# Two expert blocks moved ahead of the last routing, with a third expert weight buffer: cross-attention, mixture of experts and a transformer block on one Trainium2 core

## The chip, the cores and the metric

The kernel runs on one core of a Trainium2 chip. The metric is the device time of one execution in microseconds (us). Five engines each run their own program in order: TensorE (PE in the profile; its weight loads are PEld), VectorE (DVE), ScalarE (ACT), GpSimd (POOL) and SyncE (SP), which here only issues transfers. They meet through semaphores: an instruction waits until a counter has a value, and raises another when it is done. [...]

## What is computed

The input `x` is 16 sequences of 128 tokens of 256 numbers. Four layers follow, each added to `x`: cross-attention to a context, a feed-forward layer with a shared part and 16 routed experts, cross-attention again, and a block of its own with causal attention, layer norms and 8 experts. The end of that block is where the change is:

```
logits = h2 @ Wr + br
topv = jax.lax.top_k(logits, TOP_K)[0]
kmask = logits >= topv[..., -1:]
w = jax.nn.softmax(jnp.where(kmask, logits, -jnp.inf), axis=-1)
mid = jax.nn.gelu(jnp.einsum('bsd,edf->bsef', h2, e_w1) + e_b1, approximate=False)
eo = jnp.einsum('bsef,efd->bsed', mid, e_w2) + e_b2
moe = jnp.einsum('bse,bsed->bsd', w, eo)
return moe + a
```

Each of the 2048 tokens goes to its two best experts of eight (more where logits tie); an expert is 256 to 1024 to 256, all in float32.

## The kernel before

Tokens are handled in 16 tiles of 128 (one sequence each). The three attention stages are called layers 0, 1 and 2; `attention(layer)` runs one `step` for each tile, and the step of tile b also carries the end of tiles b - 1 to b - 4 (residual, second layer norm, logits of the router). After the last step a `finish` completes the last tiles.

**Routing of layer 2.** It runs in three batches: tiles 0 to 7, 8 to 11 and 12 to 15 (line 343). For each, DVE picks the two best experts in a chain of small dependent instructions (`choose`, line 1178), PE counts by small matmuls how many earlier tokens chose the same expert (`rank`, line 1725), DVE turns that into a slot number (`place`, line 1237), and POOL scatters the token rows to `xg_d`, a buffer in the device's memory that has 2304 rows for each expert, with two indirect transfers for each tile (`dispatch`, line 715). Batch 0 is chosen and placed during steps 12 and 13 and scattered, 16 transfers, after the steps of tiles 13, 14 and 15 (line 348). Batch 1 follows in `finish`, batch 2 after it. `count_blocks` and `table` (lines 1250 and 1273) then turn the totals into a list of blocks of 256 slots: an expert has as many as its count needs, the last of them of 128 slots where that is enough. SP writes zeros behind the last row of every expert (`zero_tail`, line 390) before a block is read.

**The expert blocks.** For every block, SP loads 256 rows from `xg_d` (line 523), PE turns them (line 1881), ACT scales them (line 981), and eight pieces of the hidden layer follow: PE's two matmuls of the first weight (line 1957), ACT's Gelu (line 1025), PE's matmuls of the second weight (line 1966), which add up in one PSUM bank. DVE adds the second bias (line 1561) and multiplies by the token's weight; POOL adds the rows to the output in memory by two indirect transfers (line 775). The output was first filled with the attention's sums: SP stores them tile by tile (line 510). PE's program order is written by hand; experts run in the order 0 to 7, in a loop over pairs.

**The weights of an expert** are 2.2 MB: `w1`, `w2` and a bias row, three transfers of `load1` (lines 369 to 372). There are two buffers. Experts 0 and 1 are loaded by POOL during steps 2 and 4 of layer 2; expert e + 2 is loaded by POOL once the last block of expert e is scattered (line 779).

**PE between attention and experts.** While DVE routes batch 2 and POOL scatters, PE has nothing of use to do and runs matmuls whose results nobody reads (`keep_busy`, lines 1949 and 1952): 24 before the last `rank` and 88 after it.

## Time and profile before

| | |
|---|---|
| runs shown, us | 1030.71, 1025.52, 1028.68; median 1028.68 |
| the profiled execution: its own time | 1021.86 us |
| its span, first to last instruction | 1020.2 us |
| busy: PE, PEld, DVE, ACT, POOL | 92%, 73%, 54%, 56%, 44% of the span |
| mean granted clock of TensorE | 0.975 of full speed |
| memory read and written | 51.39 MB and 36.66 MB |

A timeline row gives the start, the duration, the engine, the line of the kernel, the instruction, what it writes and reads (the names of tiles without their buffer numbers) and how many were merged; in brackets stands the idle time of the engine just before and who ended it. Tiles that lie in shared storage go by its name: `room` is the block's token rows, their turned form and the block's output; `bank` is PSUM. A float32 matmul of the program is two records of PE.

### The profile page before, as it was taken

How to read it: one execution, taken by the hardware profiler on the slowest of the kernel's cores; microseconds unless marked ns; L12 is line 12 of the kernel's file. 1: busy time of each engine (PE TensorE's matmuls, PEld its weight loads, DVE VectorE, ACT ScalarE, POOL GpSimd, SP SyncE). 2: the span in 40 equal slices, each digit the busy share in tenths (PEclk: the TensorE clock that was granted, in tenths of full speed). 3: DMA queues.
4: the chain of work that ended last, by engine and by line, in shares of the span. 5: the costliest groups of instructions: out<-in, count | busy, mean ns of one | idle time of the engine just before them, and what ended most of it. 6: DMA issues, size and time to landing. Idle time of an engine off the chain costs nothing.

```text
span 1020.2 us, 23239 instructions
## 1 busy us (share of the span) xinstructions
PE 937.7 (92%) x6842; PEld 739.8 (73%) x6843; DVE 553.6 (54%) x1418; ACT 568.1 (56%) x2254; POOL 444.0 (44%) x823
## 2 busy tenths in 40 slices
PE   6999999797998899999999999969769999999995
PEld 5788877555775677777777777744658888888884
DVE  3778887774444798888778788865001110101111
ACT  5787877412321777777778888750324443534443
POOL 4443335563332566776454334466223223333232
PEclk9999999799999999999999999979879999999998
DMA  6622131175771111110023000026155224343321
GB/s 213 183 68 78 51 125 43 48 256 171 238 228 62 49 47 33 42 36 17 2 89 105 12 10 16 32 82 173 42 186 126 37 37 115 50 112 66 96 37 26
DMA packets 70197, 87.68 MB, mean 86 GB/s; under 512 B 12804, under 2 KB 61132, under 8 KB 70124
## 3 DMA queue, kind: packets, MB, share of 16 engines
q0 software_dynamic: 17744, 41.20, 14.9%
q1 hardware_dynamic: 44064, 37.67, 12.5%
q10 hardware_dynamic: 8316, 7.91, 2.5%
q8 instruction: 37, 0.61, 0.3%
q14 instruction: 36, 0.29, 0.1%
HBM read 51.39 MB, written 36.66 MB: 86 GB/s over the span
## 4 chain that ended last, share of the span: by engine, by line
PE 70%; DVE 8%; ACT 7%; issue 6%; POOL 5%; DMA 3%; POOLq 0%; ACTq 0%; DVEq 0%; SPq 0%
PE bank L1957 12%; PE bank L1966 12%; PE bank L1650 6%; PE bank L1664 6%; ACT Pr L873 5%; PE bank L1694 4%; PE bank L1627 4%; PE bank L1635 4%; PE bank L1678 4%; POOL xg_d L720 3%; PE bank L1861 2%; PE bank L1620 2%; PE bank L1901 2%; PE bank L1881 2%; PE bank L1913 2%
## 5 line engine op out<-in xcount | busy, mean ns | idle before, releaser
L873 ACT ACTIVATE Pr<-bank,negm 128x128 f32<-128x128 f32 x768 | 274.1, 385 | 43.8 <-DVE negm L1070 39.3
L873 ACT ACTIVATION_READ_ACCUMULATOR Pr<-bank,negm 128x1 f32 x768 | 171.7, 224 | 0.0
L1957 PE MATMUL bank<-room,w 128*128 128x256 f32 (+1 forms) x672 | 156.2, 361 | 14.3 <-issue 11.2
L1561 DVE TENSOR_TENSOR room<-bank,b_cur 128x512 f32<-128x512 f32 x21 | 14.5, 691 | 263.3 <-PE bank L1966 243.2
L1957 PEld LDWEIGHTS bank<-room,w 128*128 128x128 f32 x672 | 122.6, 195 | 32.5 <-issue 12.8
L1070 DVE TENSOR_REDUCE negm<-bank 128x4 f32<-128x512 f32 x192 | 130.8, 683 | 26.9 <-PE bank L1650 12.8
L1077 DVE COPY PT<-bank 128x512 f32<-128x512 f32 x192 | 130.2, 678 | 15.5 <-PE bank L1664 9.0
L1664 PE MATMUL bank<-ident,Pr 128*128 128x128 f32 x768 | 114.8, 278 | 10.4 <-ACT Pr L873 10.3
L578 POOL TENSOR_TENSOR note<-eps 128x1 f32<-128x1 f32 x92 | 19.8, 215 | 213.1 <-DVE room L1566 149.0
L1650 PE MATMUL bank<-room,Qt 32*128 32x256 f32 x768 | 108.7, 400 | 2.6 <-DVE PT L1077 2.5
L1664 PEld LDWEIGHTS bank<-ident,Pr 128*128 128x128 f32 x768 | 89.3, 142 | 28.9 <-ACT Pr L873 16.7
L1025 ACT ACTIVATE PT<-bank,b_cur 128x256 f32<-128x256 f32 (+1 forms) x84 | 37.7, 448 | 93.9 <-PE bank L1957 93.9
L720 POOL DMA_INDIRECT xg_d<-xn_all,slot_x x64 | 62.8, 981 | 43.0 <-DVE slot_x L1243 25.3
L1966 PE MATMUL bank<-w,Pr 128*128 128x256 f32 x296 | 79.0, 384 | 1.5 <-ACT Pr L1025 1.5
L1650 PEld LDWEIGHTS bank<-room,Qt 32*128 32x128 f32 x768 | 65.6, 184 | 20.2 <-issue 7.9
L594 POOL TENSOR_TENSOR var_eps<-mv,eps 128x1 f32<-128x1 f32 x48 | 9.1, 189 | 158.0 <-DVE mv L1047 158.0
L621 POOL TENSOR_TENSOR room<-Kt,pairmask 128x256 f32<-128x256 f32 x96 | 57.6, 620 | 44.4 <-ACT Kt L853 44.4
L775 POOL DMA_INDIRECT out<-room,tok_i x42 | 66.6, 1586 | 19.2 <-issue 19.2
L1966 PE MATMUL bank<-w,PT 128*128 128x256 f32 x296 | 74.3, 380 | 0.0
L1025 ACT ACTIVATE Pr<-bank,b_cur 128x256 f32<-128x256 f32 (+1 forms) x84 | 37.1, 448 | 64.2 <-PE bank L1957 64.1
L1678 PE MATMUL bank<-PT,Vpad 128*32 128x128 f32 x1536 | 62.6, 281 | 4.8 <-DVE PT L1077 4.8
L1678 PEld LDWEIGHTS bank<-PT,Vpad 128*32 128x32 f32 x1536 | 36.5, 110 | 37.7 <-issue 23.4
(279 smaller groups left out, 1766.2 us busy)
## 6 DMA issues: line engine op xcount, KB each, us to landing
w<-in_L_ffn_e_w POOLq DMA_DIRECT2D x16, 1024.0 KB, 7.5
yg_d<-zeros SPq DMA_DIRECT2D x32, 256.0 KB, 2.5
XL<-xg_d SPq DMA_DIRECT2D x23, 256.0 KB, 3.3
room<-xg_d SPq DMA_DIRECT2D x22, 265.0 KB, 2.8
yg_d<-XL ACTq DMA_DIRECT2D x22, 256.0 KB, 3.2
ctx<-in_ctx SPq DMA_DIRECT2D x32, 128.0 KB, 2.1
xg_d<-zeros SPq DMA_DIRECT2D x8, 265.0 KB, 4.4
xg_d<-zeros SPq DMA_DIRECT2D x8, 256.0 KB, 3.5
```

The lines of the kernel that those rows point to most:

```text
L621: pool.tensor_tensor(Kbd[p][:, c, :, :], Kt[p][:, c, :].unsqueeze(1).broadcast_to([P, 2, P]), pairmask[:, :].unsqueeze(2).broadcast_to([P, ...
L720: pool.indirect_dma_start(xg_d[phase][:, :], row_of(slot_x[phase][:, b, r:r + 1]), xn_all[:, b, 0:(D, ROW)[phase]], None).then_inc(s_scat[ ...
L775: pool.indirect_dma_start(out_rows[:, :], row_of(tok_i[:, h:h + 1]), ysb[:, h, :], None, bounds_check=NT - 1, oob_is_err=False, compute_op ...
L873: i = act.activation(Pr[g % 2][:, j, :], ps_S[g][:, P * j:P * j + P], ACT.Exp, bias=negm[g][:, j:j + 1], accum_out=sums[p][:, h:h + 1])
L1025: act.activation(hid[f % 4][:, 0:n], ps_h[f % 4][:, 0:n], ACT.Gelu, bias=b1_cur[p][:, f:f + 1]).then_inc(s_bact[1], 1)
L1070: dve.tensor_reduce(negm[g][:, :], ps_S[g][:, :].rearrange("p (h k) -> p h k", h=HG), AX_X, ALU.max, negate=True).then_inc(s_max, 1)
L1077: dve.tensor_copy(PT[g % 2][:, :, :].rearrange("p h k -> p (h k)"), ps_S[g][:, :]).then_inc(s_PT, 1)
L1650: i = pe.matmul(ps_S[g][:, BT * c:BT * c + BT], Qt[p][rows, c, :], Kbd[p][rows, c, :, :].rearrange("p h k -> p (h k)"), start=(c == 0), st ...
L1664: i = pe.transpose(ps_S[g][:, P * j:P * j + P], Pr[g % 2][:, j, :], ident[:, :])
L1678: i = pe.matmul(ps_OR[rows, P * half:P * half + P], Vpad[p][:, head(g, j), :], PT[g % 2][:, j, :], start=(e == 0), stop=(e == 1))
L1957: m = pe.matmul(ps_h[f % 4][:, 0:n], w1[p][:, c, P * f:P * f + P], xgT[:, c, 0:n], start=(c == 0), stop=(c == DC - 1))
L1966: m = pe.matmul(ps_y[:, D * h:D * h + D], hid[f % 4][:, P * h:P * h + P], w2[p][:, f, :], start=(f == 0 and h == 0), stop=(f == FC - 1), s ...
```

## The change

After batch 0 of layer 2 is ranked, the kernel finds the two experts with the most tokens so far. The first 256 slots of each are run as blocks 0 and 1, on PE in the middle of the routing of the last tiles; later blocks start behind them (`taken_n`). The weights of these two experts are no longer loaded early, since they are known only then: SP loads them into buffers 0 and 1, writes zeros behind the rows of the two experts, and loads the rows of the two blocks. A third buffer lies on `XL`, the residual stream of layer 2, which is free once the last sums are made. Expert e uses buffer (e + 2) mod 3; SP loads experts 0, 1 and 2, POOL the others, three ahead. POOL scatters batch 1 only when both early blocks have been read, since zeros and tokens share rows. Ties are scattered in two parts. PE's matmuls without a reader go away in layer 2. ACT, DVE, POOL and PE run the experts as eight written-out sections in place of a loop.

The diff, cut to its core (`add_bias` and `weigh` are the two halves of the old `outputs`, `gelu1` is the body of the old loop on ACT, and `add_block` that of POOL's `expert`; `block_tokens`, `hidden1` and `down1` move with their bodies almost as they were; `first_place` and `first_expert` load a register from `first_i`):

```diff
+WB = 3
+NR = 2
...
+w1.append(XL[:, 0:NB // 2, :].rearrange("p b d -> p (b d)").rearrange("p (c f) -> p c f", c=DC))
+w2.append(XL[:, NB // 2:NB, :])
...
-    def block_loads1():
-        for b in range(NB - 1):
+    def store_sums(lo, hi):
+        for b in range(lo, hi):
             sp.wait_ge(s_again, b + 1)
             sp.dma_start(out_rows[P * b:P * b + P, :], X[:, b, :]).then_inc(s_base, 16)
+    def block_loads1():
+        def load(r, k):
+            sp.wait_ge(s_xgT[1], k)
+            sp.wait_ge(s_meta, k)
+            sp.dma_start(xg[:, :, 0:ROW], xg_d[1][bass.ds(r, BT), :].rearrange("(h p) d -> p h d", p=P)).then_inc(s_xg[1], 16)
+        store_sums(0, NB - 5)
+        sp.wait_ge(s_first_i, 1)
+        for i in range(NR):
+            load1(sp, i, first_expert(sp, i), s_wP)
+        for i in range(NR):
+            r = first_place(sp, 2 * NR + i)
+            sp.dma_start(xg_d[1][bass.ds(r, BT), :].rearrange("(h p) d -> p h d", p=P), zeros[:, :, :]).then_inc(s_early, 16)
+        store_sums(NB - 5, NB - 2)
+        sp.wait_ge(s_early, 16 * NR)
+        sp.wait_ge(s_scat[1], 32 * BATCH[0][1])
+        sp.wait_ge(s_tie_end, 1)
+        sp.wait_ge(s_S, NG * 3 * NB)
+        r = first_place(sp, NR)
+        sp.dma_start(xg[:, :, 0:ROW], xg_d[1][bass.ds(r, BT), :].rearrange("(h p) d -> p h d", p=P)).then_inc(s_xg[1], 16)
+        store_sums(NB - 2, NB - 1)
+        load(first_place(sp, NR + 1), 1)
+        sp.wait_ge(s_again, NB)
+        sp.wait_ge(s_xl, 3 * NB)
+        load1(sp, home_of(0), 0, s_wP)
         sp.wait_ge(s_behind[1], 1)
         for e in range(E1):
             zero_tail(sp, 1, e)
+        sp.wait_ge(s_yb, 1)
+        load1(sp, home_of(1), 1, s_wP)
         sp.wait_ge(s_tab[1], 1)
         n = all_blocks(sp, 1)
+        r = first_row(1, 0)
         sp.wait_ge(s_zero[1], 16 * E1)
         sp.wait_ge(s_scat[1], 32 * NB)
-        sp.wait_ge(s_tie_end, 1)
-        def load(r, k):
-            sp.wait_ge(s_xgT[1], k + 1)
-            wait(sp, s_meta, k)
-            sp.dma_start(xg[:, :, 0:ROW], xg_d[1][bass.ds(r, BT), :].rearrange("(h p) d -> p h d", p=P)).then_inc(s_xg[1], 16)
-        load(0, 0)
+        sp.wait_ge(s_tie_end, 2)
+        load(r, NR)
+        sp.wait_ge(s_yb, NR)
+        load1(sp, home_of(2), 2, s_wP)
         with sp.Fori(1, n) as k:
-            load(first_row(1, k), k)
-        load(0, n)
+            load(first_row(1, k), k + NR)
+        load(0, n + NR)
...
-            if layer == 2 and b in (2, 4):
-                load1(pool, b // 2 - 1, b // 2 - 1)
...
+        if layer == 2:
+            pool.wait_ge(s_first_i, 1)
+            n = pool.value_load(first_i[0:1, 3 * NR:3 * NR + 1], min_val=0, max_val=NT * E1)
+            dispatch_ties(0, n, 0, BATCH[0][1])
...
+                pool.wait_ge(s_xg[1], 16 * NR)
+                stand(14)
             dispatch(layer // 2, 1, range(*BATCH[1]))
...
+        for k in range(NR):
+            add_block(k)
...
+            if e + WB < E1:
+                load1(pool, home_of(e + WB), e + WB, s_wB)
...
+                if i == 1 and layer == 2:
+                    block_tokens(1, 0)
+                    act.wait_ge(s_b1, 1)
+                if i == 2 and layer == 2:
+                    for f in range(2):
+                        gelu1(0, 0, f, BT, 2)
...
+    for f in range(2, FC):
+        gelu1(0, 0, f, BT, 2)
+        if f == 5:
+            route_exp(1, 2)
+    block_tokens(1, 1)
+    hidden1(1, 1, BT)
...
+    def note_seen():
+        plan(dve.tensor_copy(seen[:, :], ps_rank[0][:, 8 * E1:10 * E1]))
...
+        for i in range(NR):
+            plan(dve.tensor_reduce(top_n[:, i:i + 1], rest, AX_X, ALU.max))
+            plan(dve.tensor_tensor(cand_n[:, :], rest, top_n[:, i:i + 1].broadcast_to([P, E1]), ALU.is_equal))
+            yield
+            plan(dve.scalar_tensor_tensor(cand_n[:, :], cand_n[:, :], -BIG, io, ALU.mult, ALU.add))
+            plan(dve.tensor_reduce(top_e[:, i:i + 1], cand_n[:, :], AX_X, ALU.min))
+            yield
+            plan(dve.tensor_tensor(fullest[i][:, :], cand_n[:, :], top_e[:, i:i + 1].broadcast_to([P, E1]), ALU.is_equal))
+            if i < NR - 1:
+                plan(dve.scalar_tensor_tensor(rest_n[:, :], fullest[i][:, :], -BIG, rest, ALU.mult, ALU.add))
+                rest = rest_n[:, :]
+            yield
+        e, r, z = (first_f[:, NR * i:NR * i + NR] for i in range(3))
+        plan(dve.tensor_scalar(e, top_e[:, :], BIG, None, ALU.add))
+        plan(dve.tensor_scalar(r, e, float(CAP), None, ALU.mult))
+        yield
+        plan(dve.tensor_tensor(z, r, top_n[:, :], ALU.add))
+        plan(dve.tensor_reduce(first_f[:, 3 * NR:3 * NR + 1], seen[:, E1:2 * E1], AX_X, ALU.add))
+        yield
+        dve.tensor_copy(first_i[:, 0:3 * NR + 1], first_f[:, 0:3 * NR + 1]).then_inc(s_first_i, 1)
+        plan(dve.tensor_tensor(taken_n[:, :], fullest[0][:, :], fullest[1][:, :], ALU.add))
+        plan(dve.tensor_scalar(cand_n[:, :], seen[:, 0:E1], float(BT), None, ALU.min))
+        yield
+        plan(dve.tensor_tensor(taken_n[:, :], taken_n[:, :], cand_n[:, :], ALU.mult))
+        dve.wait_ge(s_first_i, 1)
+        for i in range(NR):
+            biases(first_expert(dve, i), i)
+    def biases(e, p):
+        dve.tensor_scalar(b1_cur[p][:, :], vec[:, bass.ds(ROW_E + FC * e, FC)], 1.0, None, ALU.mult).then_inc(s_b1, 1)
...
+    e_first = [first_expert(dve, i) for i in range(NR)]
+    add_bias(0, 0)
+    weigh(e_first[0], 0)
+    biases(0, 0)
     count_blocks(1)
     table(1, ps_tot[:, 32:32 + E1])
+    add_bias(1, 1)
+    weigh(e_first[1], 1)
...
+        if phase == 1 and batch == 0:
+            for t in range(hi):
+                pe.matmul(ps[:, hi * n:hi * n + n], ones_b[:, :], picked[1][:, 1 + t, :], start=(t == 0), stop=(t == hi - 1))
+            for t in range(hi):
+                pe.matmul(ps[:, hi * n + n:hi * n + 2 * n], ones_b[:, :], tied[:, t, :], start=(t == 0), stop=(t == hi - 1))
...
+    def finish_round(phase, t):
+        block_tokens(1, 0)
+        turn_last(phase, 2, t)
+        pe.wait_ge(s_wP[0], 48)
+        pe.wait_ge(s_xgTe[1], 1)
+        pe.wait_ge(s_lge, 2 * NB - 2)
+        hidden1(0, 0, 0, BT, 2)
+        logits(phase, NB - 2, 0, ps_FL[2])
+        hidden1(0, 0, 1, BT, 2)
+        down1(0, 0, 0, BT)
+        turn_last(phase, 3, t)
+        hidden1(0, 0, 2, BT, 2)
+        down1(0, 0, 1, BT)
+        logits(phase, NB - 1, 1, ps_FL[3])
+        rank(phase, 1)
+        for f in range(3, 7):
+            hidden1(0, 0, f, BT, 2)
+            down1(0, 0, f - 1, BT)
+        rank(phase, 2)
+        totals(phase)
+        hidden1(0, 0, 7, BT, 2)
+        block_tokens(1, 1)
+        down1(0, 0, 6, BT)
+        down1(0, 0, 7, BT)
+        pe.wait_ge(s_wP[1], 48)
+        pe.wait_ge(s_xgTe[1], 2)
...
-    keep_busy(ps_A, 24)
-    rank(1, 2)
-    totals(1)
-    keep_busy(ps_A, 88)
...
+    pe.wait_ge(s_lge, 2 * NB)
+    for f in range(FC):
+        hidden1(1, 1, f, BT)
+        if f:
+            down1(1, 1, f - 1, BT)
+    down1(1, 1, FC - 1, BT)
...
-    block_tokens(1, 0)
-    with pe.Fori(0, E1 // 2) as i:
-        for p in range(2):
-            pe.wait_ge(s_wB[p], 48 * i + 48)
-            k0, full, half = sizes_of(pe, 1, 2 * i + p)
-            with pe.If(full > 0):
-                with pe.Fori(0, full) as j:
-                    block1(p, k0 + j, BT)
-            with pe.If(half > 0):
-                block1(p, k0 + full, P)
...
+    block_tokens(1, NR)
+    for e in range(E1):
+        p = home_of(e)
+        if e < WB:
+            pe.wait_ge(s_wP[p], 96 if e else 48)
+        else:
+            pe.wait_ge(s_wB[p], 48 * (e // WB))
+        k0, full, half = sizes_of(pe, 1, e)
+        with pe.If(full > 0):
+            with pe.Fori(0, full) as j:
+                block1(p, k0 + j, BT)
+        with pe.If(half > 0):
+            block1(p, k0 + full, P)
```

## Rows read from the trace of the kernel before

**Rows 1.** Busy time in three stretches: us, busy per engine, TensorE clock, DMA share, GB/s.
```profile
677.00:681.00 4.00, 0.00 (x0) 0.00 (x0) 0.70 (x1) 0.00 (x0) 3.42 (x6) 0.68 0.28 102
743.00:749.00 6.00, 0.00 (x0) 0.00 (x0) 0.17 (x1) 0.10 (x1) 5.00 (x6) 0.52 0.74 242
765.00:1001.00 236.00, 232.16 (x1135) 202.92 (x1134) 23.27 (x57) 104.24 (x208) 74.06 (x114) 1.00 0.33 73
```

**Rows 2.** Chain of waits in order of time, 640 to 830 us: start, us, what.
```profile
711.60 4.58 DMA xg_d<-xn_all,slot_x
716.24 2.90 DMA room<-xg_d
...
739.17 9.42 DMA b_cur<-in_L_ffn_e_b
...
795.42 1.73 PE bank L1957 x8
...
809.67 1.73 PE bank L1957 x8
```

**Rows 3.** Timeline of PE, 655 to 765 us: start, us, instruction, idle before.
```profile
685.65 1.02 PE L1721 MATMUL bank<-wr,xfT 128*128 128x8 f32 x4 [0.90 <-ACT xfT L845]
...
689.35 6.68 PE L1582 MATMUL bank<-causal,ident_b 128*128 128x512 bf16 x24
...
696.27 0.54 PE L1740 MATMUL bank<-picked,ones_b 128*128 128x8 bf16 x16
...
697.12 19.15 PE L1582 MATMUL bank<-causal,ident_b 128*128 128x512 bf16 x88
...
719.28 1.00 PE L1881 MATMUL bank<-ident,room 128*128 128x128 f32 x4 [3.01 <-DMA room<-xg_d]
721.45 2.08 PE L1957 MATMUL bank<-room,w 128*128 128x128 f32 x8 [1.17 <-ACT room L981]
...
750.01 3.71 PE L1957 MATMUL bank<-room,w 128*128 128x256 f32 x8 [8.99 <-issue]
```

**Rows 4.** Timeline of DVE, 670 to 681 us.
```profile
672.21 0.68 DVE L1077 COPY PT<-bank 128x512 f32<-128x512 f32 x1
...
680.30 0.82 DVE L1127 TENSOR_SCALAR xf<-XL,mv,rstd 128x256 f32<-128x256 f32 x1 [3.73 <-POOL rstd L614]
```

**Rows 5.** DMA issues: KB each, median us to landing (the last: window 741 to 743).
```profile
b_cur<-in_L_ffn_e_b POOLq DMA_DIRECT2D x8, 128.0 KB, 8.2
...
ctx<-in_ctx SPq DMA_DIRECT2D x32, 128.0 KB, 2.1
...
xg_d<-zeros SPq DMA_DIRECT2D x8, 265.0 KB, 4.4
...
room<-xg_d SPq DMA_DIRECT2D x1, 265.0 KB, 7.4
```

**Rows 6.** Busy time in two stretches near the start, with many loads on SP's queue.
```profile
20.00:24.00 4.00, 2.75 (x20) 2.15 (x18) 2.95 (x5) 3.75 (x20) 1.23 (x2) 1.00 1.09 364
...
16.50:26.00 9.50, 8.09 (x72) 6.13 (x73) 6.09 (x12) 7.62 (x38) 2.11 (x4) 1.00 0.90 284
```

**Rows 7.** Timeline of SP's queue: the eight zero writes.
```profile
699.58 9.78 SPq L393 DMA_DIRECT2D xg_d<-zeros  x8
```

**Rows 8.** Timeline of ACT, first expert block.
```profile
722.16 1.28 ACT L1025 ACT_TABLE_LOAD   x1 [0.67 <-issue]
```

**Rows 9.** Timeline of POOL: first late dispatch, then expert weight loads.
```profile
692.05 1.03 POOL L720 DMA_INDIRECT xg_d<-xn_all,slot_x  x1 [5.69 <-DVE slot_x L1243]
...
772.33 1.35 POOL L370 DMA_DIRECT2D w<-in_L_ffn_e_w  x1
...
857.84 1.37 POOL L370 DMA_DIRECT2D w<-in_L_ffn_e_w  x1
...
896.07 1.40 POOL L370 DMA_DIRECT2D w<-in_L_ffn_e_w  x1
...
939.09 1.35 POOL L370 DMA_DIRECT2D w<-in_L_ffn_e_w  x1
```

**Rows 10.** The page's costliest groups: the bias addition of DVE.
```profile
L1561 DVE TENSOR_TENSOR room<-bank,b_cur 128x512 f32<-128x512 f32 x21 | 14.5, 691 | 263.3 <-PE bank L1966 243.2
```

More of the change, by code:

```diff
@@ L103, in build @@
         br_all = sb("br_all", [P, E1])
-        b2_cur = [sb(f"b2_cur{i}", [P, D]) for i in range(2)]
+        b2_cur = [sb(f"b2_cur{i}", [P, D]) for i in range(WB)]
         zeros = sb("zeros", [P, 2, ROW])
@@ L167, in build @@
         pad = sb("pad", [P, 2])
+        seen = sb("seen", [P, 2 * E1])
+        rest_n = sb("rest_n", [P, E1])
+        cand_n = sb("cand_n", [P, E1])
+        fullest = [sb(f"fullest{i}", [P, E1]) for i in range(NR)]
+        top_n = sb("top_n", [P, NR])
+        top_e = sb("top_e", [P, NR])
+        taken_n = sb("taken_n", [P, E1])
+        first_f = sb("first_f", [P, 8])
+        first_i = sb("first_i", [P, 8], I32)
         pw = room[0][:, 0, :, :].rearrange("p h (k e) -> p (h k) e", e=E0)
@@ L292, in build @@
         s_acc = sem("s_acc")
-        s_wB = [sem(f"s_wB{i}") for i in range(2)]
+        s_wB = [sem(f"s_wB{i}") for i in range(WB)]
         s_b1 = sem("s_b1")
@@ L759, in combine, with add_block @@
                 pool.wait_ge(s_base, 16 * (NB - 1))
-                def expert(e, p, more):
+                def add_block(k):
+                    pool.wait_ge(s_meta, k + 1)
+                    pool.wait_ge(s_sum, 32 * k + 16)
+                    stand(9)
+                    for h in range(2):
+                        pool.tensor_copy(tok_i[:, h:h + 1], meta[:, bass.ds(k, 1), h, E1:E1 + 1].rearrange("p o w -> p (o w)")).then_inc(s_tok, 1)
+                    pool.wait_ge(s_tok, 2 * k + 2)
+                    pool.wait_ge(s_yo[1], k + 1)
+                    stand(10)
+                    for h in range(2):
+                        pool.indirect_dma_start(out_rows[:, :], row_of(tok_i[:, h:h + 1]), ysb[:, h, :], None,
+                                                bounds_check=NT - 1, oob_is_err=False,
+                                                compute_op=ALU.add).then_inc(s_sum, 16)
@@ L781, in combine @@
-                with pool.Fori(0, E1 // 2 - 1) as i:
-                    for p in range(2):
-                        expert(2 * i + p, p, True)
-                for p in range(2):
-                    expert(E1 - 2 + p, p, False)
+                        add_block(k0 + j)
+                    if e + WB < E1:
+                        load1(pool, home_of(e + WB), e + WB, s_wB)
                 n = all_blocks(pool, 1)
-                pool.wait_ge(s_sum, 32 * n + 16)
+                pool.wait_ge(s_sum, 32 * n + 32 * NR + 16)
@@ L1275, in table @@
                 n = NE[phase]
[L1276 removed]
+                c, nb, st = cnt[:, n * phase:n * phase + n], nblk[:, 0:n], first[:, 0:n]
                 nk = 4 * E0
@@ L1320, in step @@
                     places = routes and b == ROUTE_A + 1
+                    plans = layer == 2 and isinstance(b, int) and b > ROUTE_A + 1
                     def route(pieces):
+                        for _ in range(1 if plans else 0):
+                            next(firsts, None)
                         for _ in range(pieces if routes else 0):
@@ L1411, in attention @@
                     step(b, b % 2, b // 2 + 1)
+                for _ in firsts if layer == 2 else ():
+                    pass
                 if layer != 1:
@@ L1541, in _, with add_bias, weigh @@
             place(1, 2)
+            def add_bias(home, k):
+                dve.wait_ge(s_by[1], k + 1)
+                wait(dve, s_sum, 32 * k + 16 if not isinstance(k, int) or k else 0)
+                dve.tensor_tensor(ysb[:, :, :], ps_y[:, :].rearrange("p (h d) -> p h d", h=2),
+                                  b2_cur[home][:, :].unsqueeze(1).broadcast_to([P, 2, D]), ALU.add).then_inc(s_yb, 1)
+                dve.wait_ge(s_yb, k + 1)
+                dve.wait_ge(s_meta, k + 1)
+            def weigh(e, k):
+                for h in range(2):
+                    i = dve.tensor_scalar(ysb[:, h, :], ysb[:, h, :],
+                                          meta[:, bass.ds(k, 1), h, bass.ds(e, 1)].rearrange("p o w -> p (o w)"), None, ALU.mult)
+                i.then_inc(s_yo[1], 1)
@@ L1570, in _ @@
-            dve.wait_ge(s_vec, 1)
-            biases(0, 0)
-            with dve.Fori(0, E1 // 2) as i:
-                for p in range(2):
-                    outputs(2 * i + p, p)
+                    add_bias(home_of(e), k0 + j)
+                    weigh(e, k0 + j)
         @block.tensor
```

213 lines of the change are left out of this document (105 added, 108 removed).

## The prediction

> **What bounds the kernel now.** I read the stages first [rows 1]. From 765 to 1001 us PE works for 232.2 of 236 us at full clock: there only fewer or shorter matmuls help. In the seam before that, from the last attention step to the first steady block, it does not: nothing from 677 to 681, nothing from 743 to 749, and in both the granted clock falls to the lower of its two levels (0.52 is almost all 1.2 GHz). Then I read the chain of waits through the seam [rows 2]: POOL's last scatter lands after 4.58, the first block's rows take 2.90, and later the weights of expert 2 take 9.42. So the seam is bound by routing, then by scatters, then once by weights. The steady blocks start at 795.42 and 809.67, 14.25 apart: that is what one full block costs.
>
> PE's timeline shows what it does there [rows 3]. Logits of tile 14 run at 685.65, matmuls without a reader from 689.35 and again from 697.12, the first rows come at 719.14, the first hidden piece runs at 721.45. That one is 128 columns wide, and the one at 750.01 has 256: experts 0 and 1 have half a block each, so expert 1 is over before the weights of expert 2 are there, and PE stands 8.99. Nothing else in the seam is PE's own limit.
>
> **What the change takes away.** Two full blocks leave the steady part: 2 x 14.25 = 28.5. Expert 2 then starts warm: its first eight records took 3.71 against 1.73 in a steady block, so 2.0 more. The wait for its weights goes if they come in time. The gain is less whatever the seam grows by. I take the start of expert 2, 750.01, as the mark and follow the new order to it.
>
> **When the early experts are known.** Counting them adds 16 small matmuls to the first rank; 16 such took 0.54 [rows 3], and one DVE copy. All later scatters of batch 0 queue behind that place, so I add 0.6 to everything after. DVE ended its last step at 672.9 [rows 4]. Of the 18 small planning instructions (I count 0.2 each) ten lie in steps 14 and 15, where DVE waits for others, and five more and a conversion run before the experts' numbers are out: 674.6. The rest and two register loads take about 3 us; their cover is DVE's wait of 3.73 for POOL at 680.30 [rows 4]. Without that cover they would cost 3.
>
> **The first transfers.** All of them go on SP's queue: two experts' weights (4.46 MB), zeros behind the two experts (0.54 MB), then, after a wait for the zeros, the rows of block A. POOL loses its six early issues, which were under attention and cost nothing. On POOL's queue the bias row of an expert, 128 KB issued behind 2 MB of weights, lands after 8.2, while 128 KB alone take 2.1, and the rows of one block issued while weights ran on another queue took 7.4 [rows 5]. So I hold the zeros back until the weights are through. The Trainium skill, page "DMA: Bandwidth & Descriptors", section "Queues, rings and completion order", says that each DMA engine consumes one queue's descriptors in ring order and that a semaphore's increment lands only after every earlier write of that engine, across queues. The trace agrees (8.2 and 7.4).
>
> The rate: loads on SP's queue ran at 284 GB/s over 9.5 us and at 364 over 4 [rows 6]; one expert in 9.42 is 237 [rows 2]. I take 284, the longest stretch on this queue. SP's first issue is at 675.8 (one register load and issue, 1.2, as 9.78 for eight [rows 7]); 5.0 MB take 17.6 and the landing 2.1: 695.5. Another 1.2 and 2.9: the rows are there at **699.6** (fast end 695.7, slow end 703.1). The same page's fit, 2.0 us and 436 GB/s, would by an estimate land the weights some 6 us earlier; the measured 9.42 of one expert is above that fit.
>
> **What stands behind it on PE.** Block A's transposes come ahead of the turns and logits of tiles 14 and 15 and of both remaining ranks. Before, these ran at 685.65 to 697. Now PE waits from about 686 to 699.6 at the low clock, and the routing of the last tiles waits with it. Then: 2.3 from rows to the first hidden piece; 14.25 for block A; 4.8 for the turns, logits, ranks and totals between (685.65 to 689.35, and 696.03 to 697.12); 2.0 for the low clock. Two more ScalarE table loads (1.28 each [rows 8]) lie beside PE's work, one of them before the first Gelu. Block A ends at 723.0. Bounds: the low clock costs 2.0 to 6.8, the second if it lasts until the next rank (three hidden and two output pieces of 0.86, two turns and two logits, 6.8 of work, at half speed).
>
> POOL's new wait for both early rows has all 16 late scatters behind it, but the second rows come at about 706, and batch 1 is placed only at about 712. The scatters then run from 712 to 733, 20 us after 692.05 [rows 9], and land at 735. They are the next to be late.
>
> **The second wait.** DVE adds block A's bias (0.69 [rows 10]), weighs it and loads a bias before it counts the blocks: 724.9. SP's eight zero writes start 1.2 later and take 9.8 [rows 7], the last lands after 4.4 [rows 5]: 740.0. In between SP issues the weights of expert 1, and the rows of the next block come behind them: 2.2 MB at 284 from 737.5, then the rows, 747.5; with a shared queue, 740.0 + 7.4, the same. Block B began at 723.0 and ended at 737.3, so PE stands ten us at the low clock here. First hidden piece of expert 0 at 749.8, against 721.45. Experts 0 and 1 took 19.6 without the wait (721.45 to 750.01, less 8.99). Their weights, and those of expert 2, issued after block B's output at about 745, land before they are needed. Expert 2 starts at 769.4.
>
> The new table instructions (four, under 1 us) are hidden by the zero writes; without that cover they cost their time. From the fourth expert on weights come three experts ahead; before, no such wait shows after 765 [rows 1], so I count nothing. The written-out sections replace loop returns: nothing.
>
> **The sum.** 769.4 - 750.0 = +19.4; less 28.5, less 2.0: **-11.1 us**. The profiled execution took 1021.86 with a span of 1020.2, so it would take 1010.8. The median of the runs is 1028.68, 6.8 above it; I carry the difference over: **1017.6**. The ends of the rate, at both waits, and of the low clock, not all of one sign at once, give -17 to -5: 1011.7 to 1023.7. A measurement of this kernel tells about 0.5%, 5.1 us, from no change.
>
> **Rivals.**
> *No hold-back.* If zeros and rows pass the weights, block A's rows come at 689.3 (zeros issued at 680.8, 4.4, 1.2, 2.9), 10.3 earlier, and the second rows land 2.9 after their issue, not 7.4: -26, 1002.7. For it: SP's queue is another one than the one I read 8.2 from. Against: 7.4 was taken across queues.
>
> *The clock stays low through block A.* It is made of pieces with waits between, and the matmuls that kept PE busy are gone. All up to the last rank at half speed is 15.6 more, 2.0 of it counted: +2.5, 1031.2. Against: after 750.01 PE was back at full clock within one block. The Trainium skill, page "TensorE: Matmul & The Clock Gate", section "Part 1: The HAM clock gate (the "warmup" mystery)", says that the throttled state is the default and activity releases it; by that rule broken work risks this.
>
> *Block A's rows come late (slower).* Place: the transposes ahead of tile 14 on PE. Price: each us of lateness goes to the end, since logits, ranks, scatters and counts all queue behind. It decides from 710.7, when the gain is used up, and costs over 0.5% from 715.8; at 718 it is +7.3, 1036.0. That needs the 5.0 MB to move at 174 GB/s (break-even) or 139. For it: scatters and stores share the engines. Against: the slowest row is 237.
>
> *The second expert isn't full.* If it has under 256 slots in tiles 0 to 7, no full block leaves it: +3.2, 1031.8. Weight loads follow the end of experts: 772.33 to 857.84 is six blocks for expert 3, and 896.07 to 939.09 three for expert 5 [rows 9]; half of three is enough, so this is unlikely.
>
> **Chances.** Forecast 0.57, no hold-back 0.11: faster 0.68. Low clock 0.11 and second expert 0.06: within 0.5%, 0.17. Late rows 0.15: slower. The forecast's own range, 1011.7 to 1023.7, has to take in cases of both signs: up to 1034 it holds the low clock, the second expert and about half of the late rows; down to 1008 it holds the fast end. Left out are the no hold-back case and the rest of the late rows, about 0.19.
>
> **What would show it.** Right: block A's transposes near 700 with PE idle and the clock low before them; zeros landing just after the weights; batch 1's first scatter near 712; the zero writes after block A's output; a second idle stretch of PE near 737 to 749 ended by block rows; 19 blocks in the steady part. Wrong, if block A starts before 692 or after 708, if the second idle stretch is missing, if a wait for weights shows after expert 2, or if steady blocks are not 14.25.

## The result and the profile after

| | before | after |
|---|---|---|
| median of 8 runs, us | 1027.83 (1025.52 to 1030.71) | 1022.33 (1018.68 to 1027.32) |
| after over before | | 0.9954, 95% interval 0.9933 to 0.9975 |
| the profiled execution, its span, us | 1021.86, 1020.2 | 1018.68, 1016.7 |
| mean granted clock of TensorE | 0.975 | 0.962 |

The medians lie 5.5 us (0.54%) apart, half of the 11.1 that were predicted. The ratio of the runs, 0.9954, says 4.7 us (0.46%), and its interval reaches from 2.6 to 6.9. So the kernel became faster, by about the 0.5% given as what a measurement can tell from no change.

The stages of the changed kernel, in the view of busy time by stretch (us, busy time of each engine with its count, granted clock, DMA share, GB/s), answer to [rows 1]:

```profile
688.40:702.60 14.20, 0.00 (x1) 0.01 (x1) 2.58 (x12) 0.00 (x0) 1.43 (x3) 0.50 0.82 262
702.60:725.30 22.70, 21.97 (x145) 18.94 (x146) 8.68 (x48) 12.07 (x24) 7.10 (x9) 0.80 0.43 147
725.30:739.30 14.00, 14.00 (x65) 11.86 (x63) 7.80 (x31) 3.79 (x8) 9.56 (x11) 1.00 0.87 223
739.30:751.50 12.20, 0.05 (x2) 0.06 (x1) 0.00 (x0) 0.00 (x0) 3.87 (x6) 0.63 1.08 270
751.50:776.70 25.20, 21.15 (x109) 18.35 (x109) 3.31 (x9) 9.23 (x25) 10.33 (x18) 0.77 0.54 139
776.70:1001.00 224.30, 221.93 (x1095) 194.47 (x1096) 22.75 (x56) 78.55 (x182) 72.68 (x111) 1.00 0.35 84
```

Before, PE stood still for 8.99 us in one place for weights; now it stands for 14.2 us ahead of block A and 12.2 behind block B, and each time a stretch at a mixed clock follows (0.80, 0.77). The stretch from 776.70, where expert 2 starts, is as full as before. The chain of waits through the seam (start, us, what) says what each stop hung on; lines 388 to 390 are an expert's three transfers, 421 and 552 zero writes, 544 and 559 row loads:

```profile
683.82 4.22 SPq L390
...
690.33 8.51 DMA xg_d<-zeros
...
699.57 2.99 DMA room<-xg_d
...
736.69 8.08 DMA out<-X
...
748.18 4.36 DMA out<-room,tok_i
...
752.63 0.70 DVE room L1672
...
756.87 8.44 DMA room<-xg_d
...
776.67 1.99 PE bank L1891 x8
```

The first stop is the one foreseen: the last zeros land 8.51 after their issue, behind 4.46 MB of weights, then the rows take 2.99. Not foreseen is what comes before: SP stands 4.22 in the issue of a bias row, so that the zeros go out only from 689.14 on. The end of the chain was not foreseen either: the store of the last tile's sums (8.08) holds block A's scatter, the scatter holds DVE, and DVE's product holds SP, which then sends expert 2's weights ahead of the rows of the fourth block. PE's timeline shows that stop, in the middle of experts 0 and 1 (the first two rows are the start of the third block, the last is expert 2):

```profile
751.48 1.09 PE L1886 MATMUL bank<-ident,room 128*128 128x128 f32 x4 [12.15 <-DMA room<-xg_d]
753.67 2.08 PE L1891 MATMUL bank<-room,XL 128*128 128x128 f32 x8 [1.11 <-ACT room L964]
...
762.32 0.61 PE L1891 MATMUL bank<-room,XL 128*128 128x128 f32 x4
765.35 0.66 PE L1886 MATMUL bank<-ident,room 128*128 128x128 f32 x4 [2.42 <-DMA room<-xg_d]
765.84 1.39 PE L1900 MATMUL bank<-XL,PT 128*128 128x256 f32 x4
767.28 2.07 PE L1891 MATMUL bank<-room,w 128*128 128x128 f32 x8
...
776.67 1.99 PE L1891 MATMUL bank<-room,w 128*128 128x256 f32 x8 [0.47 <-ACT room L964]
```

SP's queue over the same time; its last issues of weights before the two row loads are the ones that count:

```profile
737.41 0.47 SPq L388 DMA_DIRECT2D w<-in_L_ffn_e_w  x1
...
738.69 4.09 SPq L390 DMA_DIRECT2D b_cur<-in_L_ffn_e_b  x1
745.29 0.38 SPq L544 DMA_DIRECT2D room<-xg_d  x1
753.35 0.37 SPq L388 DMA_DIRECT2D w<-in_L_ffn_e_w  x1
...
756.87 20.23 SPq L544 DMA_DIRECT2D room<-xg_d  x3
```

**A mark that both kernels have.** DVE normalises tile 13 at 680.30 before [rows 4]. After, the same instruction stands 4.1 later:

```profile
684.41 0.82 DVE L1191 TENSOR_SCALAR xf<-XL,mv,rstd 128x256 f32<-128x256 f32 x1 [1.06 <-POOL rstd L667]
```

The early blocks did not make that delay: for tile 0, ahead of all new work in layer 2, the same instruction is already 3.86 later (first line before, second after), and from there to tile 13, with the 16 small matmuls and the planning, come 0.25 more.

```profile
536.54 0.82 DVE L1127 TENSOR_SCALAR xf<-XL,mv,rstd 128x256 f32<-128x256 f32 x1
```

```profile
540.40 0.82 DVE L1191 TENSOR_SCALAR xf<-XL,mv,rstd 128x256 f32<-128x256 f32 x1
```

So I measure the change from this mark to the end of the span: 1020.2 - 680.30 = 339.9 before, 1016.7 - 684.41 = 332.3 after. I call that the stretch. It holds nearly all that the early blocks and the third buffer could touch, and it is 7.6 shorter.

### The profile page after: what moved, and what is told of

Same layout as the page of the kernel before. It is cut to its first block, busy times and chain, and to the rows that moved or that the text cites. A ratio compares the mean times of both kernels' runs of the same rounds, so it can differ in the third digit from the quotient of the medians.

```text
span 1016.7 us, 22894 instructions
## 1 busy us (share of the span) xinstructions
PE 916.6 (90%) x6745; PEld 732.5 (72%) x6746; DVE 557.0 (55%) x1441; ACT 546.0 (54%) x2235; POOL 437.2 (43%) x816
## 4 chain that ended last, share of the span: by engine, by line
PE 68%; DVE 8%; ACT 7%; issue 5%; DMA 5%; POOL 4%; SPq 1%; POOLq 0%; ACTq 0%; DVEq 0%
PE bank L1891 12%; PE bank L1900 11%; PE bank L1774 6%; PE bank L1788 6%; ACT Pr L928 5%; PE bank L1818 4%; PE bank L1751 4%; PE bank L1759 4%; PE bank L1802 4%; POOL xg_d L778 3%; PE bank L2075 2%; PE bank L1744 2%; PE bank L1886 2%; PE bank L2079 2%; PE bank L2087 2%
## 5 line engine op out<-in xcount | busy, mean ns | idle before, releaser
L1891 PE MATMUL bank<-room,w 128*128 128x256 f32 (+1 forms) x352 | 82.5, 363 | 2.7 <-ACT room L964 1.5
L1774 PEld LDWEIGHTS bank<-room,Qt 32*128 32x128 f32 x768 | 65.7, 184 | 20.6 <-issue 7.9
L1891 PE MATMUL bank<-room,XL 128*128 128x256 f32 (+1 forms) x320 | 76.0, 367 | 1.8 <-ACT room L964 1.1
L1891 PEld LDWEIGHTS bank<-room,w 128*128 128x128 f32 x352 | 64.2, 198 | 12.7 <-ACT room L964 3.5
L1891 PEld LDWEIGHTS bank<-room,XL 128*128 128x128 f32 x320 | 59.7, 198 | 10.3 <-ACT room L964 1.5
```

The lines of the kernel that those rows point to most:

```text
L1774: i = pe.matmul(ps_S[g][:, BT * c:BT * c + BT], Qt[p][rows, c, :], Kbd[p][rows, c, :, :].rearrange("p h k -> p (h k)"), start=(c == 0), st ...
L1891: m = pe.matmul(ps_h[f % ways][:, 0:n], w1[p][:, c, P * f:P * f + P], xgT[:, c, 0:n], start=(c == 0), stop=(c == DC - 1))
```

## The experiments

Sixteen runs. The stretch is each profiled execution's span less the start of the instruction above; the ratio is over the kernel before, run on the same chip. Three traces of the changed kernel have a stretch of 330.9 to 332.7, so a difference of less than 2 between single traces tells nothing.

| run | median, us | ratio, 95% interval | tile 13 at | stretch |
|---|---|---|---|---|
| changed kernel | 1022.33 | 0.9954 (0.9933 to 0.9975) | 684.41 | 332.3 |
| third_only | 1018.19 | 0.9929 (0.9906 to 0.9952) | 687.40 | 328.9 |
| rows_before_w2 | 1015.52 | 0.9915 (0.9885 to 0.9944) | 687.96 | 327.9 |
| rows_before_w1 | 1020.23 | 0.9954 (0.9932 to 0.9975) | 685.99 | 331.5 |
| a_first | 1013.90 | 0.9886 (0.9853 to 0.9919) | 689.83 | 323.2 |
| route_first | 1011.96 | 0.9866 (0.9833 to 0.9900) | 684.00 | 324.9 |
| late_all | 1012.54 | 0.9866 (0.9829 to 0.9903) | 691.40 | 323.7 |
| warm | 1017.92 | 0.9919 (0.9890 to 0.9949) | 686.18 | 329.3 |
| full_b | 1008.22 | 0.9814 (0.9783 to 0.9845) | 688.75 | 317.5 |
| full_c | 1006.02 | 0.9791 (0.9774 to 0.9808) | 688.16 | 320.1 |
| full_d | 996.61 | 0.9720 (0.9692 to 0.9747) | 683.40 | 308.7 |
| before, traces 2 and 3 | 1023.59, 1021.91 (one run each) | | 680.43, 680.55 | 341.6, 339.8 |
| changed, traces 2 and 3 | 1017.90, 1020.81 (one run each) | | 683.32, 688.01 | 332.7, 330.9 |
| before_pad, twice | 1027.42, 1026.60 (one run each) | | 685.93, 684.81 | 339.9, 340.2 |

**The third buffer alone.** In the kernel before, SP loads expert 2 into the third buffer; nothing runs early:

```diff
+                sp.wait_ge(s_again, NB)
+                sp.wait_ge(s_xl, 3 * NB)
+                load1(sp, 2, 2, s_wP)
                 sp.wait_ge(s_behind[1], 1)
...
-                        load1(pool, p, e + 2)
+                        load1(pool, e % 3, e + 3, s_wB)
```

> The kernel before with the third weight buffer alone (expert 2's weights issued by SP right after the last sums, the other weights three experts ahead, eight written-out expert sections; no early blocks). Theory (the buffer carries the gain, the early blocks as ordered give part of it back): PE's wait of 8.99 us before 750.01 goes and expert 2's first records run at full clock (another 2.0), so 9 to 11 us less than before: 1017 to 1019 us, ratio 0.989 to 0.991, less than the whole change's 1022.3. Rival (the wait for weights only hides another one, for the block's rows, or the weights are late again): 0 to 3 us less than before, 1025 to 1028.

Measured 1018.19, and the stretch is 11.0 shorter than the first trace of before. Expert 2 starts without the 8.99 and at full speed (1.99 for eight records, where before [rows 3] has 3.71):

```profile
748.59 1.99 PE L1958 MATMUL bank<-room,XL 128*128 128x256 f32 x8 [0.45 <-ACT room L984]
```

The buffer alone brings more than the whole change. The early blocks, in the order that the change gives them, cost 3.4 us (332.3 against 328.9; 2.0 to 3.8 by the three traces of the changed kernel).

**The fourth block's rows.**

```diff
                 load(r, NR)
+                load(first_row(1, 1), 1 + NR)
                 sp.wait_ge(s_yb, NR)
                 load1(sp, home_of(2), 2, s_wP)
-                with sp.Fori(1, n) as k:
+                with sp.Fori(2, n) as k:
```

> The changed kernel, but SP issues the rows of expert 1's block ahead of expert 2's weights. Theory (the rows come late because they queue behind 2.2 MB of weights): the rows land about 757 instead of 765.3, PE's gap of 4.4 us between expert 0 and expert 1 shrinks to under 1, so 3.4 to 4 us less than the changed kernel's 1022.3: 1018 to 1019. Rival (rows and weights share the DMA engines in any order, or expert 2's weights come late instead): within 1 us of 1022.3.

The stretch fell by 4.4 (3.0 to 4.8 against the three traces of the changed kernel), where the theory said 3.4 to 4. From the first hidden piece of expert 0 to the start of expert 2 it is 19.0 (756.64 to 775.61) instead of 23.0. The rows took 2.8 us from issue to landing, against 8.4 in the changed kernel, and PE no longer waits for them:

```profile
764.79 0.60 PE L1887 MATMUL bank<-ident,room 128*128 128x128 f32 x4
765.22 1.03 PE L1901 MATMUL bank<-XL,PT 128*128 128x256 f32 x4
767.14 1.15 PE L1892 MATMUL bank<-room,w 128*128 128x128 f32 x8 [0.89 <-ACT room L965]
```

The Trainium skill, page "DMA: Bandwidth & Descriptors", section "Queues, rings and completion order", says that each DMA engine consumes one queue's descriptors in ring order. The trace agrees (8.4 behind 2.2 MB, 2.8 ahead of them).

**The third block's rows.** `load1` of expert 1, with its wait for `s_yb`, moves behind `load(r, NR)`.

> The changed kernel, but SP issues the rows of expert 0's block (the third block) ahead of expert 1's weights. Theory (the rows wait for SP, which stands 4.1 us in the last weight issue, and then queue behind the weights): they are issued when the last zeros land, about 741.7 instead of 745.3, and land 3 to 4.4 later, at 745 to 746 instead of 751.4; PE's second idle stretch of 12.2 us shrinks to 6 or 7; 5 to 6 us less than the changed kernel: 1016.5 to 1017.5. Rival (the landing of the zeros or the shared DMA engines set it): rows land at 749 or later, 0 to 2 us less: 1020.5 to 1022.5.

The theory was right on the rows and wrong on the time. The rows came as it said (746.62 with tile 13 at 685.99 is 745.0 on the changed kernel's clock), PE's idle stretch fell to 6.85, and nothing was gained: 331.5. PE met the next two waits:

```profile
746.62 1.09 PE L1886 MATMUL bank<-ident,room 128*128 128x128 f32 x4 [6.85 <-DMA room<-xg_d]
748.82 2.08 PE L1891 MATMUL bank<-room,XL 128*128 128x128 f32 x8 [1.11 <-ACT room L964]
754.95 1.19 PE L1900 MATMUL bank<-XL,Pr 128*128 128x256 f32 x2 [4.05 <-DVE room L1672]
765.79 1.12 PE L1886 MATMUL bank<-ident,room 128*128 128x128 f32 x4 [3.57 <-DMA room<-xg_d]
```

The 4.05 is block B's output, which DVE can't take out of PSUM while block A's scatter reads the buffer; that scatter waited for the last tile's store and then took 7.60 to land, where it took 4.36 in the changed kernel. The 3.57 is the wait of the experiment above.

**All three waits at once.** Both moves above, and SP stores the last tile's sums:

```diff
-                sp.wait_ge(s_again, NB)
+                store_sums(NB - 1, NB)
...
-                pool.dma_start(out_rows[P * (NB - 1):P * NB, :], X[:, NB - 1, :]).then_inc(s_sum, 16)
-                pool.wait_ge(s_base, 16 * (NB - 1))
+                pool.wait_ge(s_base, 16 * NB)
```

> The changed kernel with the rows of the third and the fourth block ahead of the weights of experts 1 and 2 on SP's queue, and the last tile's sums stored by SP early, so that block A's scatter need not wait for that store. Theory (moving the rows alone brought nothing since PE then stood 4.05 us for DVE, which waited for block A's scatter, itself behind the store of the last tile that took 8 us, and 3.6 for the fourth block's rows): all three waits gone, 8 to 11 us less than the changed kernel from tile 13 on, 321 to 324; median 1011 to 1014. Rival (the scatters on POOL are slow by themselves and another wait follows): 4.4 or less, as for the rows of the fourth block alone, 328 or more.

323.7, 8.6 less than the changed kernel. The 4.05 and the 3.57 are gone from PE's timeline. That the rows of the third block alone gave nothing was thus no limit of the memory; three things were late together.

**Half the weights first.** The zeros and the fullest expert's weights come first, block A's rows next, then the second expert's weights:

```diff
-                for i in range(NR):
-                    load1(sp, i, first_expert(sp, i), s_wP)
...
+                load1(sp, 0, first_expert(sp, 0), s_wP)
                 store_sums(NB - 5, NB - 2)
...
                 store_sums(NB - 2, NB - 1)
+                load1(sp, 1, first_expert(sp, 1), s_wP)
                 load(first_place(sp, NR + 1), 1)
```

> The changed kernel, but SP issues the two early zero writes first, then the weights of the fullest expert alone, then block A's rows, and the second expert's weights after those. Theory (block A waits for 4.46 MB of which it needs half): its rows land at 691 to 695.5 instead of 702.6, everything behind it on PE moves with it, 7 to 11 us less than the changed kernel: 1011.5 to 1015.5. Rival (the seam is bound by what follows, the 16 late scatters or block B's weights, so that PE only waits later): 3 us less at most, 1019 to 1022.5, with a longer second idle stretch of PE.

323.2, 9.1 less. Block A starts 9.6 after tile 13, where it was 18.2, and the last scatter of batch 0 has become what holds its rows (687.93, 6.63 long):

```profile
687.93 6.63 DMA xg_d<-xn_all,slot_x
...
695.49 3.90 DMA room<-xg_d
```

**Routing ahead of block A.** PE, ACT and DVE finish the last tiles' routing, counts and table before block A:

```diff
-                block_tokens(1, 0)
-                turn_last(phase, 2, t)
...
+                for i in range(2, 4):
+                    turn_last(phase, i, t)
+                    logits(phase, NB - 4 + i, i % 2, ps_FL[i])
+                rank(phase, 1)
+                rank(phase, 2)
+                totals(phase)
+                block_tokens(1, 0)
```

> The changed kernel, but PE, ACT and DVE finish the routing of the last tiles (turns, logits, both ranks, totals, counts and table) before block A, inside the time in which PE waits for block A's rows. Measured from DVE's normalising of tile 13 to the end of the span, where the changed kernel takes 332.3 us and the kernel before 339.9. Theory (the late scatters, counts and zero writes are late because PE does their matmuls behind block A's rows): batch 1's first scatter moves from 716 to about 708, when block B's rows have been read, the zero writes move by 15 and end under the scatters, the third block's rows land at 736 to 738 instead of 751.4, before block B ends or just after, and PE's second idle stretch of 12 us goes, but for up to 4 us in which the second product waits for block A's scatter: 318 to 324, a median of 1008 to 1014. Rival (POOL's scatters set the third block in either order): under 4 us less than the changed kernel, 328.5 or more.

324.9, 7.4 less than the changed kernel, 0.9 short of the theory's range. The routing fits into PE's idle time: block A starts 18.8 after tile 13, as late as in the changed kernel (18.2). But the third block's rows were still 4.5 late, and DVE's 2.0 and the fourth block's 3.6 follow:

```profile
702.76 1.11 PE L1882 MATMUL bank<-ident,room 128*128 128x128 f32 x4 [2.30 <-DMA room<-xg_d]
740.14 1.08 PE L1882 MATMUL bank<-ident,room 128*128 128x128 f32 x4 [4.53 <-DMA room<-xg_d]
746.41 1.19 PE L1896 MATMUL bank<-XL,Pr 128*128 128x256 f32 x2 [1.99 <-DVE room L1668]
757.10 1.12 PE L1882 MATMUL bank<-ident,room 128*128 128x128 f32 x4 [3.60 <-DMA room<-xg_d]
```

**The clock.** `keep_busy(ps_A, 60)` ahead of block A's transposes and `keep_busy(ps_B, 52)` ahead of the third block's.

> The changed kernel with matmuls that nobody reads in PE's two idle stretches: 60 before block A's transposes, 52 before the third block's. Theory (about 2 us of low clock in block A and 2 in the third and fourth blocks, as the prediction counted): the granted clock stays at full through both blocks, 3 to 5 us less than the changed kernel's 332.3 from tile 13 on; median 1017 to 1019.5. Rival (the pieces with low clock lie beside waits for DMA and POOL, so a faster PE only waits longer): within 1 us, 331.5 to 333.

329.3, 3.0 less than the first trace of the changed kernel, 1.6 to 3.4 less than the three. The granted clock is 1.00 through block A, where it was 0.80:

```profile
688.00:702.50 14.50, 14.50 (x60) 7.11 (x59) 4.41 (x19) 0.88 (x3) 1.79 (x4) 0.83 0.87 285
702.50:722.50 20.00, 18.64 (x149) 15.34 (x148) 8.67 (x48) 10.95 (x22) 6.03 (x7) 1.00 0.53 179
```

From block A's transposes to block B's took 17.3 instead of 20.6, so the low clock cost 3.2 there. Of these 3.2 only 1.7 are left where expert 2 starts (90.6 after tile 13, 92.3 in the changed kernel). The second filler brought nothing: PE then waited 5.63 for the fourth block's rows.

**All together.** `full_b` has the edits of `late_all`, `a_first` and `route_first`, with block B's rows ahead of the second expert's weights. `full_c` also puts the zero writes ahead of expert 0's weights. `full_d` also gives block B's rows a buffer of their own, so that both early blocks are read at once:

```diff
+        xg2 = room[0][:, 1, :, :].rearrange("p h k -> p (h k)")[:, 0:2 * ROW].rearrange("p (h w) -> p h w", h=2)
...
+                r = first_place(sp, NR + 1)
+                sp.dma_start(xg2, xg_d[1][bass.ds(r, BT), :].rearrange("(h p) d -> p h d", p=P)).then_inc(s_xg2, 16)
                 store_sums(NB - 2, NB - 1)
```

> All reorderings together: early zeros first, the fullest expert's weights, block A's rows, block B's rows, then the second expert's weights; the last tiles' routing before block A; rows of the third and fourth block ahead of weights; the last tile's sums stored early. Theory: block A starts 10 us after the normalising of tile 13 or, where PE's routing takes longer, at 17 (it took 16.8 in the kernel before), ends at 37, block B at 51; batch 1 scatters from about 20, its 16 transfers end at 40, the rows of the third block at 48: no idle stretch of PE over 2 us between the blocks; experts 0 and 1 take 19.6; expert 2 starts at 71 to 76 instead of 92.3: 311 to 317, median 1001 to 1007. Rival (DMA engines are full in this stretch, so weights or rows come late in any order): 320 or more.

> All reorderings together as in the run before, and the eight zero writes ahead of expert 0's weights on SP's queue. There the third block's rows were issued 53.2 us after tile 13 since SP stood 8.6 us in the issue of expert 0's bias row and the zeros queued behind 4.4 MB. Theory: zeros issued from 21 us, through before the last scatters land at about 47; the third block's rows issued at 47 to 48, in place at 50 to 51; PE's idle stretch of 7.3 us shrinks to 1 to 3; 4.5 to 6.5 us less than the 317.45 there: 311 to 313, median 1001 to 1004. Rival (expert 0's weights become the wait, or the zeros land with the scatters anyway): 316 or more.

> As full_c, and block B's rows have a buffer of their own and are read together with block A's, so that POOL's late scatters need not wait until block A's rows are turned (they began 21.2 us after tile 13, and the slots of batch 1 were ready at 11.75 in the kernel before). Theory: batch 1 scatters from 12 to 14, the 16 transfers are through at 38 to 40, the third block's rows are in place before block B ends at 46 to 48, no idle stretch of PE over 1 us between blocks A, B and the third; expert 2 starts at 66 to 69: 305 to 309, median 994 to 998. Rival (weights of the second expert or expert 0 come late, since everything wants the DMA engines between 10 and 40): a wait of PE for weights, 311 or more.

`full_b` came to 317.5, a half us over the theory's range, with 7.32 of idle PE before the third block. `full_c` missed: 320.1, its rival. Beside zero writes and expert 0's weights the last scatter took 9.66 to land (4.58 before, [rows 2]), and the rows could not go before it. It sets only the last 1.4 of the delay: SP came out of the issue of a bias row at 737.71, and the last zeros landed at 737.9. That this order is worse than `full_b` is not shown: by the medians `full_c` is 2.2 us faster (1006.02 against 1008.22), and its trace is of the slowest of its five runs.

```profile
729.64 9.66 DMA xg_d<-xn_all,slot_x
...
739.50 6.37 DMA room<-xg_d
```

So all three had to come earlier. `full_d` starts the zero writes 20.1 after tile 13 (`full_c` 23.2) and the scatters earlier still: POOL's first one at 695.38 is 12.0 after tile 13, where the changed kernel's is 31.9 (716.31).

```profile
694.64 0.19 POOL L637 TENSOR_TENSOR note<-eps 128x1 f32<-128x1 f32 x1 [5.17 <-DMA room<-xg_d]
695.38 1.03 POOL L785 DMA_INDIRECT xg_d<-xn_all,slot_x  x1 [0.55 <-issue]
```

PE's rows of the third and fourth block and of expert 2 have no wait over 1.2 us any more:

```profile
732.13 0.60 PE L1891 MATMUL bank<-ident,room 128*128 128x128 f32 x4
733.84 1.16 PE L1896 MATMUL bank<-room,XL 128*128 128x128 f32 x8 [1.11 <-ACT room L969]
...
751.82 1.99 PE L1896 MATMUL bank<-room,w 128*128 128x256 f32 x8 [0.55 <-ACT room L969]
```

Expert 2 starts 68.4 after tile 13 (92.3 in the changed kernel, 69.7 before). 308.7 and 996.61 are inside the theory's numbers, and this kernel beats all the others. It lies 20.2 under the third buffer alone. How much of that is due to the two early blocks is not shown, since the new order of SP's transfers was not tried on `third_only`.

**The part before tile 13.** Three traces each of both kernels, and the kernel before with one unused bias buffer more:

```diff
-        b2_cur = [sb(f"b2_cur{i}", [P, D]) for i in range(2)]
+        b2_cur = [sb(f"b2_cur{i}", [P, D]) for i in range(3)]
```

> The kernel before, one more execution with a trace. In the first trace DVE normalised tile 13 at 680.30; in the traces of eight other kernels, which share everything up to layer 2, that stands at 684.0 to 691.4. Theory (the first expert stage takes a different time in every execution, and the first trace caught a short one): tile 13 at 684 to 691, a stretch of 339 to 341 us from there to the end, span 1024 to 1031. Rival (the change itself, by what it puts elsewhere in the program, delays the first part by 4 us or more): tile 13 at 679 to 682 again.

> The changed kernel, one more execution with a trace, for the same question from the other side. Theory: the stretch from tile 13 to the end is 331 to 334 us again, and only the part before it differs (684 to 691). Rival (the seam itself scatters by 5 us, so that the comparisons by trace mean little): a stretch outside 330 to 335.

> The kernel before with one more bias buffer that nothing uses (every tile declared behind it lies 1 KB further on in SBUF, as in the changed kernel). In both traces of before DVE normalised tile 13 at 680.3 and 680.4, in the eleven of other kernels at 683.3 to 691.4, and the difference comes up between 235 and 265 us, in the routed stage of the first feed-forward layer. Rival A (where the tiles lie decides): tile 13 at 683 or later. Theory (that stage takes a different time in each execution): anywhere from 680 to 691. Rival B (the larger program decides): 680 to 681.

> The kernel before, a third trace. Theory (chance): tile 13 anywhere from 680 to 691, and at least one of this and the next over 683. Rivals A and B (something fixed in the program): 680 to 681 again.

> The padded kernel before, a second trace. Rival A: tile 13 at 683 or later again; rival B: 680 to 681 again; theory: not the same as the first by over 1 us.

> The changed kernel, a third trace: tile 13 stood at 684.4 and 683.3. Theory (chance): 680 to 691; rivals A and B (fixed): 683 to 685. From tile 13 to the end in all cases 331 to 334.

Of the unpadded kernel before all three traces have tile 13 within 0.25 us; the padded one is 4.3 to 5.6 later:

```profile
685.93 0.81 DVE L1127 TENSOR_SCALAR xf<-XL,mv,rstd 128x256 f32<-128x256 f32 x1 [3.73 <-POOL rstd L614]
```

The changed kernel's three spread over 4.7 (683.32 to 688.01). So the delay is not made by the early blocks: a kernel without them has it too, and so does `third_only` (687.40). That where the tiles lie plays a part is likely: all 15 traces with a third bias buffer have tile 13 at 683.32 or later, the three without it at 680.55 or earlier. Rival B falls. But rival A's fixed 683 to 685 falls too, at 688.01, and executions of the unpadded kernel before ran from 1020.63 to 1030.71 with the same work. Chance and place could not be told apart further; that stays open. The stretch repeats better: 339.8 to 341.6 in five traces of before, padded or not, 330.9 to 332.7 in three of the changed kernel.

## Why the prediction was half right

The forecast was -11.1, from a start of expert 2 that was 19.4 later. By the first traces it was 26.7 later (750.01 to 776.67). 4.1 of these came before tile 13, where 0.6 was counted (of the work that the 0.6 stands for, 0.25 shows), so 3.5 of the miss lies outside the steps. I take these 3.5 off the measured times below, so that they stand on the forecast's clock. What is left is a miss of 3.8 in the steps.

- **When the experts are known, the weights, the hold-back: right.** The numbers came at 677.88, that is 674.4 (forecast 674.6). The zeros landed behind the weights at 698.84, 695.3 (695.5), and block A's rows at 702.56, 699.1 (699.6). The rival without hold-back falls. Part of the hold-back is one that the forecast lacks: the zeros went out at 689.14, 685.6, where the rival had them at 680.8, since SP stood in the issue of a bias row.
- **Block A: right in sum, the low clock mis-sized.** 22.7 from its rows to its end, forecast 23.3. The clock was counted at 2.0 and cost 3.2, inside the stated 2.0 to 6.8; the rest took about 1.8 less than counted, so that the good sum is partly luck. The rival of a clock that stays low through all of block A (15.6) falls.
- **Scatters and counts: right within 1.2.** The first late scatter at 716.31, 712.8 (712); DVE's counts at 727.16, 723.7 (724.9).
- **The third block: right in its time, wrong in its way.** First hidden piece at 753.67, 750.2 (749.8). But the rows were issued at 745.29, 741.8 (740.0) and took 6.0 (7.4): two errors that nearly cancel, by luck. Part of the later issue is a step that the forecast lacks: SP stood 4.09 us in the issue of a bias row. With the rows ahead of it (`rows_before_w1`) they went out at 743.43, which is 741.9 where the changed kernel's clock has 745.29.
- **"Experts 0 and 1 took 19.6 without the wait": this step failed.** They took 23.0 (753.67 to 776.67), and 21.8 to 24.8 in the three traces. The weights came in time, as the text said; the rows of the fourth block, queued behind them, did not. The text says when these weights land and not what stands behind them in SP's queue. `rows_before_w2`, with those rows ahead of the weights, gives the price back: 19.0.
- **The steady part: right.** From expert 2's start to the end 270.2 became 240.0, 30.2 less, forecast 30.5. No wait for weights shows after expert 2.
- **The reference: it failed.** I added 6.8 to the forecast, the distance of the first trace of before from its median. The changed kernel's first trace lies 3.7 under its median. In the traces the part ahead of tile 13 moves more than the stretch does, and the forecast took it for fixed but for 0.6. For the runs without a trace that is not shown. Three traces each give the stretch 340.4 before and 332.0 after, a change of -8.5 to set against the -11.7 that the same steps say there (-11.1 less 0.6); the medians of the runs moved by 5.5. The rest, 3.0, by this reckoning lies ahead of tile 13, and what makes it stays open.

The direction held, and the range. The rivals of late rows and of a second expert that isn't full did not come about: block A's rows were far from the break-even at 710.7, and both kernels scatter 21 blocks (42 transfers on the output's line).

## What to carry to other kernels

Moving work into a gap is worth only what the last of its inputs allows: list every transfer queued behind each large load that you add, and put the small ones that an engine waits for in front. When a fix removes a wait and no time, read PE's next two waits before you give it up; here three waits hid behind each other. And compare two kernels from an instruction that both share just ahead of the change, with more than one trace each.

## What the runs showed of the hardware

- **An issue can block its queue's engine.** In the changed kernel the bias row of an expert took SP 0.44 us to issue behind that expert's weights alone (at 679.90) and 4.22 behind two experts' (at 683.82). In `full_b` it took 8.58, behind two experts' too, and in `full_c` 14.74, behind its own expert's weights and eight zero writes:

```profile
722.18 0.75 SPq L389 DMA_DIRECT2D XL<-in_L_ffn_e_w  x1
722.97 14.74 SPq L390 DMA_DIRECT2D b_cur<-in_L_ffn_e_b  x1
```

  Everything behind it in SP's program waits as long. The Trainium skill, page "DMA: Bandwidth & Descriptors", section "Rules for kernel authors", says that spreading transfers over several queues brings no bandwidth and only saves the issuer's time; here that time was up to 14.74. Another queue for these loads was not tried.
- **A scatter of POOL lands later beside weights on another queue**: 4.58 before and 5.33 in `third_only`, beside zero writes alone, 6.63 in `a_first` with one expert's weights under way, 9.66 in `full_c` with one expert's and zero writes. These are single transfers of one trace each.
